# Another order for VectorE's work in the output stage of a graph network

**Trace summary.** The page is one execution under the profiler, slowest core; times in us unless marked ns, Lnnn a source line. Parts: engine busy times, 40 slices in busy tenths (PEclk is TensorE's granted clock), DMA queues, the critical chain, the costliest instruction groups (busy, mean ns, idle before and its releaser), DMA issues. The chain is left out here.

```text
span 1365.7 us, 28292 instructions
## 1 busy us (share of the span) xinstructions
PE 1190.0 (87%) x6986; PEld 1026.0 (75%) x6986; DVE 1045.1 (77%) x3776; ACT 836.0 (61%) x2783; POOL 842.3 (62%) x1044
## 2 busy tenths in 40 slices
PE   2899999999996898899997799999999938988881
PEld 1788998989984777777775698999999926766660
DVE  3477777777779788888885899999999776766661
ACT  0367566666667755566566466666666666877772
POOL 4688888888843544455454677777777432655555
PEclk9899999999998999999999899999999978999996
DMA  5658988888863577788786767777777425444431
GB/s 156 197 180 266 286 265 262 265 269 259 267 194 117 175 221 233 229 249 247 234 245 202 229 209 222 214 219 218 227 213 218 133 78 149 157 141 153 155 109 54
DMA packets 208938, 277.05 MB, mean 203 GB/s; under 512 B 40060, under 2 KB 140563, under 8 KB 208777
## 3 DMA queue, kind: packets, MB, share of 16 engines
q1 hardware_dynamic: 188793, 224.13, 52.9%
q0 software_dynamic: 19264, 50.85, 12.8%
q10 hardware_dynamic: 720, 0.26, 0.1%
HBM read 159.73 MB, written 117.12 MB: 203 GB/s over the span
## 5 line engine op out<-in xcount | busy, mean ns | idle before, releaser
L744 PE MATMUL banks<-m_ext,node_XT 128*128 128x257 f32 x1568 | 379.2, 385 | 0.0
L744 PEld LDWEIGHTS banks<-m_ext,node_XT 128*128 128x128 f32 x1568 | 287.4, 193 | 33.3
L770 DVE SCALAR_TENSOR_TENSOR node_X<-banks,node_be,node_X 128x256 f32<-128x256 f32 x392 | 169.4, 474 | 79.1 <-issue 39.9
L671 POOL TENSOR_TENSOR node_r<-node_vv,half 128x4 f32<-128x4 f32 (+1 forms) x202 | 214.4, 1062 | 17.2 <-ACT node_X L683 0.2
L702 ACT ACTIVATE node_XT<-banks 128x512 f32<-128x512 f32 x196 | 117.3, 598 | 161.3 <-PE banks L734 158.3
L666 POOL TENSOR_SCALAR node_vv<-node_mv 128x4 f32<-128x4 f32 (+1 forms) x202 | 58.9, 291 | 212.3 <-DVE node_mv L778 191.6
L763 DVE BATCH_NORM_STATS2 node_st<-node_X 128x6 f32<-128x256 f32 x392 | 145.8, 413 | 23.1 <-DMA node_X<-in_x 21.7
L709 ACT ACTIVATE node_sq<-node_X 128x256 f32<-128x256 f32 x392 | 157.9, 409 | 0.0
L734 PE MATMUL banks<-ident,node_X 128*128 128x128 f32 x784 | 122.8, 280 | 30.7 <-DVE node_X L784 17.7
L683 ACT ACTIVATE node_X<-node_X,node_r 128x256 f32<-128x256 f32 x326 | 146.1, 497 | 1.4 <-POOL node_r L671 1.4
L824 POOL DMA_INDIRECT ring<-in_x,src_col x100 | 106.3, 1063 | 36.7 <-issue 14.9
(11 more groups left out here) (267 smaller groups left out, 2720.6 us busy)
## 6 DMA issues: line engine op xcount, KB each, us to landing
node_X<-in_x SPq DMA_DIRECT2D x196, 256.0 KB
out<-node_X SPq DMA_DIRECT2D x196, 256.0 KB
ring<-rows SPq DMA_DIRECT2D x210, 128.0 KB
rows<-ring SPq DMA_DIRECT2D x100, 256.0 KB
rows<-ring SPq DMA_DIRECT2D x200, 128.0 KB
MB<-keeps SPq DMA_DIRECT2D x40, 320.0 KB, 5.7
store<-rows SPq DMA_DIRECT2D x90, 128.0 KB
MB<-picks SPq DMA_DIRECT2D x50, 128.0 KB
```

What stands on the lines that cost most here:

```text
L671: pool.tensor_tensor(r[:, s % 4, NT * lo:NT * hi], v, self.c.half[:, NT * lo:NT * hi], ALU.pow).then_inc(self.roots, 1)
L744: last = pe.matmul(ps[:, NT * o + k, 0:D + 1], self.XT[:, o, k * D + h * P:k * D + (h + 1) * P], c.m_ext[:, h, :], start=(h == 0), stop=(h ...
L770: last = dve.scalar_tensor_tensor(out=X[:, n % U, k, :], in0=ps[:, b + k, 0:D], scalar=self.be[:, n % 4, k:k + 1], in1=X[:, n % U, k, :], ...
```

**Starting point.**

| what | value |
|---|---|
| time, median of 3 runs | 1379.78 us |
| lowest and highest run | 1370.63 and 1596.11 us |
| the profiled execution: its own time, its span | 1367.44 us, 1365.7 us |
| TensorE matmuls busy, whole span | 1190.0 us (87%) |
| VectorE busy, whole span | 1045.1 us (77%) |
| ScalarE busy, whole span | 836.0 us (61%) |
| GpSimd busy, whole span | 842.3 us (62%) |
| TensorE, VectorE, ScalarE busy in 1200 to 1225 us | 22.79, 17.96, 18.80 us of 25 |
| granted clock in the same stretch | 0.99 |
| 89 scans of the output stage (L1656): first and last start | 1150.8 and 1333.2 us |

**Computes.**

```python
msg = (v[src] + e) * alpha[..., None]
out = jax.ops.segment_sum(msg, dst, num_segments=n).reshape(n, D_MSG)
x_r = m @ Wskip.T + bskip
beta = jax.nn.sigmoid(jnp.concatenate([out, x_r, out - x_r], axis=-1) @ Wbeta.T)
out = beta * x_r + (1.0 - beta) * out
return out @ W_m2n.T            # then: x = layernorm(x + this)
```

**Modification.** In `Output.vector` the four VectorE blocks of a step come in another order. Before: first update (tile t-4), message product (t+1), second update (t-4), scan (t). After: message product (t+1), first update (t-4), scan (t), second update (t-4). The instructions, their waits and their semaphores are the same.

```diff
@@ -1626,34 +1626,34 @@
 
         def emit(t):
             heads = "p (h d) -> p h d"
+            if live(t, -1, TILES):
+                n = t + 1
+                if n == 0:
+                    dve.wait_ge(self.weights.done, 1)
+
+                at_least(dve, self.turned, n - G + 1)
+                dve.tensor_tensor(c.MSG[:, n % G, 0:DM].rearrange(heads, h=H), c.store[:, n, 0:DM].rearrange(heads, h=H),
+                                  c.weights[:, n, :].unsqueeze(2).to_broadcast([P, H, CH]), ALU.mult).then_inc(self.made, 1)
             if live(t, 4, TILES):
                 n = t - 4
                 dve.wait_ge(self.gates_ready, n + 1)
                 dve.wait_ge(self.rows_in[n % M], self.rows_before[n % M] + 16 * (n // M + 1))
                 dve.scalar_tensor_tensor(out=self.row(n), in0=ps[:, self.PAIRS[n % 3][0], 0:D], scalar=self.gates[:, n % 3, 0:1], in1=self.row(n),
                                          op0=ALU.mult, op1=ALU.add).then_inc(self.halfway, 1)
-            if live(t, -1, TILES):
-                n = t + 1
-                if n == 0:
-                    dve.wait_ge(self.weights.done, 1)
-
-                at_least(dve, self.turned, n - G + 1)
-                dve.tensor_tensor(c.MSG[:, n % G, 0:DM].rearrange(heads, h=H), c.store[:, n, 0:DM].rearrange(heads, h=H),
-                                  c.weights[:, n, :].unsqueeze(2).to_broadcast([P, H, CH]), ALU.mult).then_inc(self.made, 1)
+            if live(t, 0, TILES):
+                if t % G == 0:
+                    dve.wait_ge(self.keeps[t // G % 2], 16 * (t // (2 * G) + 1))
+                dve.wait_ge(self.turned, t + 1)
+
+                at_least(dve, self.product, t - 4)
+                at_least(dve, self.scanned, t)
+                carry = self.AG[:, (t - 1) % 5, EDGES:EDGES + 1] if t > 0 else 0.0
+                dve.tensor_tensor_scan(self.AG[:, t % 5, :], c.MB[:, t // G % 2, t % G, :], ps[:, 5, 0:P], carry, ALU.mult, ALU.add).then_inc(self.scanned, 1)
             if live(t, 4, TILES):
                 n = t - 4
                 dve.wait_ge(self.halfway, n + 1)
                 dve.scalar_tensor_tensor(out=self.row(n), in0=ps[:, self.PAIRS[n % 3][1], 0:D], scalar=self.gates[:, n % 3, 1:2], in1=self.row(n),
                                          op0=ALU.mult, op1=ALU.add).then_inc(self.z_ready, 1)
-            if live(t, 0, TILES):
-                if t % G == 0:
-                    dve.wait_ge(self.keeps[t // G % 2], 16 * (t // (2 * G) + 1))
-                dve.wait_ge(self.turned, t + 1)
-
-                at_least(dve, self.product, t - 4)
-                at_least(dve, self.scanned, t)
-                carry = self.AG[:, (t - 1) % 5, EDGES:EDGES + 1] if t > 0 else 0.0
-                dve.tensor_tensor_scan(self.AG[:, t % 5, :], c.MB[:, t // G % 2, t % G, :], ps[:, 5, 0:P], carry, ALU.mult, ALU.add).then_inc(self.scanned, 1)
             for g in WIDENED_AT.get(t, ()):
                 v = self.va[:, g % 3, 0:GROUPS[g]]
                 dve.wait_ge(self.squared, GROUP_AT[g] + GROUPS[g])
```

More of the change, by code:

```diff
@@ L1628, in emit @@
             heads = "p (h d) -> p h d"
[L1629 to L1634, removed]
             if live(t, -1, TILES):
@@ L1644, in emit @@
                 n = t - 4
-                dve.wait_ge(self.halfway, n + 1)
-                dve.scalar_tensor_tensor(out=self.row(n), in0=ps[:, self.PAIRS[n % 3][1], 0:D], scalar=self.gates[:, n % 3, 1:2], in1=self.row(n),
-                                         op0=ALU.mult, op1=ALU.add).then_inc(self.z_ready, 1)
+                dve.wait_ge(self.gates_ready, n + 1)
+                dve.wait_ge(self.rows_in[n % M], self.rows_before[n % M] + 16 * (n // M + 1))
+                dve.scalar_tensor_tensor(out=self.row(n), in0=ps[:, self.PAIRS[n % 3][0], 0:D], scalar=self.gates[:, n % 3, 0:1], in1=self.row(n),
+                                         op0=ALU.mult, op1=ALU.add).then_inc(self.halfway, 1)
             if live(t, 0, TILES):
@@ L1656, in emit @@
                 dve.tensor_tensor_scan(self.AG[:, t % 5, :], c.MB[:, t // G % 2, t % G, :], ps[:, 5, 0:P], carry, ALU.mult, ALU.add).then_inc(self.scanned, 1)
+            if live(t, 4, TILES):
+                n = t - 4
+                dve.wait_ge(self.halfway, n + 1)
+                dve.scalar_tensor_tensor(out=self.row(n), in0=ps[:, self.PAIRS[n % 3][1], 0:D], scalar=self.gates[:, n % 3, 1:2], in1=self.row(n),
+                                         op0=ALU.mult, op1=ALU.add).then_inc(self.z_ready, 1)
             for g in WIDENED_AT.get(t, ()):
```

**Estimate beforehand.** The prediction took TensorE, at 1.64 us a tile, to bound the output stage. A loop through both engines adds 0.42 us a tile, 42 us for 100 tiles, less a fifth about 34 us: 1410 us, range 1384 to 1430.

**Outcome.** Slower: a run takes 2.5% more time than it did.

The changed kernel took 1406.12 us (median of 10 runs, 1395.78 to 1417.7). In the same series the kernel before took 1369.8 us, its lowest run 1362.66. The ratio is 1.0248, 95% interval 1.02 to 1.0297: slower by about 34 us (0.0248 x 1369.8). The kernel is slower beyond the noise; whether by more than 2% is only just shown, as the interval begins at 1.02.

The account below looks back on a forecast made before the run.

Parts of the forecast that it names:

- The size of the loop: Output stage, transpose to next transpose: 0.31 to scan, 0.40 scan, 0.48 second update, 0.87 from skip matmuls on; 2.06 us.
- the term 0.42 us a tile: Output stage: the period rises from 1.64 to 2.06 us a tile, 42 us for 100 tiles.
- What is hidden: Output stage: stalls between transpose and skip matmuls swallow part of the new wait; a fifth off, leaving about 34 us.
- The way to the other side: TensorE's 14.8 us of waits for late scans could end, giving about 1365 us; chance of faster 0.07.

**Why the prediction was right, and where two of its sizes were off.**

The main cause: the change puts VectorE's second update (it adds the skip product, times its gate, to a tile's row) behind the scan (the sum over edges). The scan waits for TensorE's transpose of the messages in the same step, and TensorE's next skip matmuls (rows times `m_ext`), which stand ahead of its next transpose, wait for the second update, since it frees their PSUM bank. The two engines so wait for each other in every tile (in 96 of 100 the trace shows scan, second update and skip matmuls one right behind the other). From transpose to transpose it takes 2.25 us in the trace after, where TensorE alone took 1.64 us before. With only the second update put back ahead of the scan, the kernel took 1367.93 us, 0.9991 of the time before. With the update left behind the scan, but the skip matmuls moved behind the transpose, it took 1354.0 us, 0.9866 of the time before, and TensorE's period in a steady tile was 1.63 us. Both open the loop in one place each, and each alone takes the whole loss away.

Point by point:

- **What bounds the stage.** The forecast said TensorE, at 1.64 us a tile, with VectorE waiting. It held: with 90 of 100 scatters left out, the kernel before ran at 1.67 us a tile on average.
- **The order of waits.** The forecast derived from the program that the update of tile t-5 would start only after the scan of step t-1, and that the skip matmuls of step t would wait for it. It held in 96 of 100 tiles: the second update starts 0.39 or 0.40 us after the scan's start, and the skip matmuls 0.60 or 0.61 us after the update's start, which is 0.15 us after its end. That the second update doesn't slip past the waiting scan follows from what the Trainium skill states in "PSUM — Partial Sum Buffer", section "Engine vs sequencer instructions": the queues of ScalarE, VectorE and GpSimd are strictly first in, first out, and matmuls start and complete in program order. The trace agrees: VectorE sits idle for 0.81 us ahead of the scan, with the second update behind it in the queue.
- **The size of the loop.** Forecast 2.06 us, measured 2.25 us, so the term 0.42 us a tile should have been 0.61 us. From transpose to skip matmuls 1.19 us were forecast and 1.31 us measured: the sum went straight from the end of the update to the start of the matmuls, and the hand-over between the two engines took 0.15 us (less 0.03, as scan and update came out a little shorter: 0.39 and 0.46 us instead of 0.40 and 0.48). From the skip matmuls to the next transpose 0.87 us were forecast and 0.94 us measured: before, the first weight load was 0.11 us ahead of its matmul (1209.64 and 1209.75 us); now it too waits, comes 0.03 us ahead (1226.42 and 1226.45 us), and the four matmuls take 1.11 us instead of 1.03. So the loop was worth about 60 us: with 90 of the 100 scatters of finished rows left out of both kernels, their output stages are 58.8 us apart.
- **What is hidden.** The forecast took off a fifth (8 us of 42) for stalls that would swallow the new wait. Measured were 28.7 us of 58.8, about half. The stalls go when the scatters of the finished rows are left out: those cost the stage 36.8 us before and only 8.1 us after. The forecast knew that there were stalls (2.07 us a tile on average against 1.64) but not which, nor that a slower pace would shrink them.
- **The sum.** Both sizes were too small, and they cancel: 42 less 8 gave 34 us forecast, 58.8 less 28.7 gives 30.1 us in the stage, and by the ratio the whole kernel lost 0.0248 x 1369.8 = 34 us. The start was not said outright: 1379.8 plus 34 would be 1413.8 us, so 1410 us starts from 1376 us, between the median of the three runs known then and their lowest, 1370.6 us. The larger series has its median at 1369.8 us, and 1406.12 us was measured. The mechanism was right, the size of the rise partly by luck.
- **The way to the other side.** It was that TensorE's 14.8 us of waits for late scans end, which they did, and that the kernel comes out at 1365 us. That needed the second update always in time, and in 96 of 100 tiles the skip matmuls started right behind it. Once the skip matmuls were moved out of its way, the kernel came out at 1354.0 us, with no wait for a late scan left. An effect like this one may so have been there, covered by the loop; no run shows it apart from the move of the skip matmuls.

**What to carry to other kernels.**

Before moving an instruction in an in-order queue, list who waits for it and where that one stands in its own queue: a move that gives an operand later, to a consumer that stands ahead of what the mover itself waits for, can turn a pipeline with slack into one in which two engines take turns, though neither has more to do. Compare the loop's length with the bottleneck's own period, and count in it the hand-overs between the engines: here 0.15 us from the end of VectorE's update to the start of the matmuls, while the way back was already within the 0.31 us from the transpose's start to the scan's. And a wait added to a stage that has other stalls isn't paid in full: ask what makes these, since a slower pace may dissolve them.

**What the runs showed of the hardware that was not expected.**

Scatters that no engine waits for until the end of the program hold up the engines. In the kernel before, from about tile 30 of the output stage on, once in some 10.6 us TensorE, VectorE and ScalarE come to rest together. One such place, from its timeline:

```profile
1245.80 0.30 PE L1584 MATMUL banks<-ident,MSG 128*128 128x128 f32 x1
...
1245.94 0.60 PE L1588 MATMUL banks<-w_out,S 128*128 128x259 f32 x2
...
1246.82 0.97 POOL L1538 DMA_INDIRECT out<-store,last_col  x1 [0.30 <-issue]
...
1248.84 0.48 DVE L1656 TENSOR_TENSOR_SCAN S<-MB,S,banks 128x128 f32<-128x128 f32 x1 [2.21 <-remote]
1248.88 0.17 ACT L1599 ACTIVATE output_part<-banks 128x2 f32<-128x2 f32 x1 [1.41 <-remote]
```

The transpose is recorded at 1245.80, the scan that needs only it starts at 1248.84, 3.04 us later, where 0.31 us is normal; ScalarE's L1599, which needs the product begun at 1245.94, starts 2.94 us after it. The DMA queues of the same kernel in 1244 to 1249 us show only the scatters at work:

```profile
q0 software_dynamic: 197, 0.46, 26.3%
```

With 90 scatters left out, this pattern is gone from both kernels: behind the sixth scan no two start more than 1.70 us apart in the kernel before and 2.32 us in the changed one. So the scatters cause these rests; how is open. The edit took away both GpSimd's work on them and their traffic, and no run tells the two apart. It is also not known why the changed kernel, at its slower pace, has shorter ones: every fifth tile comes some 0.6 us late, where the kernel before loses 2.5 us in five tiles. The named releaser, "remote", only says that no local event in the trace fits.
